# Fewer expert widths, the branch on TensorE alone, and layer 3 one token block at a time

## What was changed

The widths become 448 and 512, and only TensorE branches on them, around layers 1 and 2. ScalarE and VectorE always work on all 512 columns. Layer 3 lies behind the branch, takes always four blocks, and has the block as its outer loop: block 0 over all four weight units, then block 1 and so on. The transposes for the next expert's blocks 2 and 3 stand after blocks 0 and 1 of layer 3 instead of after units 12 and 13. ScalarE scales each block when it is done, and GpSimd scatters each block when it is scaled; before it waited for all four. The ring slots of layer 3's weights are released all at once.

```diff
-WIDTHS = tuple(range(CAP - P, CAP + 1, 32))
+WIDTHS = (CAP - P // 2, CAP)
...
-            no = eng.value_load(width_no[0:1, bass.ds(w, 1)], min_val=0, max_val=len(WIDTHS) - 1)
-
-            def choose(at):
-                if at == 0:
-                    layers(WIDTHS[0])
-                    return
-                with eng.If(no > at - 1):
-                    layers(WIDTHS[at])
-                with eng.Else():
-                    choose(at - 1)
-
-            choose(len(WIDTHS) - 1)
+            no = eng.value_load(width_no[0:1, bass.ds(w, 1)], min_val=0, max_val=1)
+            with eng.If(no > 0):
+                layers(WIDTHS[1])
+            with eng.Else():
+                layers(WIDTHS[0])
...
-                pool.wait_ge(y_ready, BLK * w + BLK)
-                pool.sem_inc(scatter_begins, 1)
                 for i in range(BLK):
+                    pool.wait_ge(y_ready, BLK * w + i + 1)
+                    pool.sem_inc(scatter_begins, 1)
                     pool.indirect_dma_start(sum_rows, bass.IndirectOffsetOnAxis(ap=idx[:, i:i + 1], axis=0), y_sb[:, i, :], None,
...
-                if AHEAD <= u < RING - 1:
-                    act.wait_ge(unit_used, (AHEAD - 1) * w + u - AHEAD + 1)
-                elif u == RING - 1:
+                if AHEAD <= u < RING:
                     act.wait_ge(y_done, BLK * w + BLK)
...
+                for m in range(2 * FK):
+                    n = 2 * FK * w + m
+                    act.wait_ge(h_done, n + 1)
+                    if m >= 2:
+                        act.wait_ge(h_ready, n - 1)
+                    nc.scalar.activation(h_full[:, m % 2, :], bank_h[m % 3][:, :], ACT.Silu)
+                    nc.scalar.activation(h_hi[m // FK][:, m % FK, :], bank_h[m % 3][:, :], ACT.Silu).then_inc(h_hi_ready, 1)
+                    if m >= FK or m % 2:
+                        unit(w, AHEAD + unit_of(m))
+                    if m in TURN_H:
+                        turned(w + 1, TURN_H.index(m))
+                for u in range(NU - 4, NU):
+                    unit(w, AHEAD + u)
+                act.wait_ge(cur_ready, w + 1)
+                for i in range(BLK):
+                    act.wait_ge(y_done, BLK * w + i + 1 + BLK)
+                    if i == 0:
+                        act.wait_ge(y_free, w + 1)
+                    nc.scalar.activation(y_sb[:, i, :], bank_y[i][:, :], ACT.Copy, scale=gate[:, i:i + 1]).then_inc(y_ready, 1)
+                    if i in TURN_Y:
+                        turned(w + 1, len(TURN_H) + TURN_Y.index(i))
...
+                for m in range(2 * FK):
+                    dve.wait_ge(h_hi_ready, 2 * FK * w + m + 1)
+                    v.tensor_tensor(h_lo[m // FK][:, m % FK, 0:CAP], h_full[:, m % 2, 0:CAP], h_hi[m // FK][:, m % FK, 0:CAP].bitcast(F32),
+                                    ALU.subtract).then_inc(h_ready, 1)
...
+                for u in range(NU - 4, NU):
+                    unit(w, AHEAD + u)
+                for i in range(len(TURN_Y)):
+                    turned(w + 1, len(TURN_H) + i)
...
-                    blocks = -(-width // P)
+
+                by_width(pe, w, layers)
+                for i in range(BLK):
+                    tok = slice(i * P, (i + 1) * P)
                     for u in range(12, NU):
-                        pe.wait_ge(unit_lo, NU * w + u + 1)
-                        for i in range(blocks):
-                            for c in range(2):
-                                k = 2 * (u - 12) + c
-                                if i == 0:
-                                    pe.wait_ge(h_ready, 2 * FK * w + FK + k + 1)
-                                at = slice(c * D, (c + 1) * D)
-                                tok = slice(i * P, min((i + 1) * P, width))
-                                last = three_pass(mm, bank_y[i][0:min(P, width - i * P), :], h_hi[1][:, k, tok], h_lo[1][:, k, tok], w_hi[:, u % RING, at], w_lo[:, u % RING, at],
-                                                  k == 0, k == FK - 1)
-                            if u == NU - 1:
-                                last.then_inc(y_done, 1 if i < blocks - 1 else BLK - i)
-                        if u < NU - 1:
-                            last.then_inc(unit_used, 1)
-                        if u in TURN_W:
-                            turn(w + 1, len(TURN_H) + TURN_W.index(u))
-
-                by_width(pe, w, layers)
+                        if i == 0:
+                            pe.wait_ge(unit_lo, NU * w + u + 1)
+                        for c in range(2):
+                            k = 2 * (u - 12) + c
+                            if i == 0:
+                                pe.wait_ge(h_ready, 2 * FK * w + FK + k + 1)
+                            at = slice(c * D, (c + 1) * D)
+                            last = three_pass(mm, bank_y[i][:, :], h_hi[1][:, k, tok], h_lo[1][:, k, tok], w_hi[:, u % RING, at], w_lo[:, u % RING, at],
+                                              k == 0, k == FK - 1)
+                    last.then_inc(y_done, 1)
+                    if i in TURN_Y:
+                        turn(w + 1, len(TURN_H) + TURN_Y.index(i))
```

More of the change, by code:

```diff
@@ L792, in build_experts @@
         unit_lo = sem("unit_lo")
-        unit_used = sem("unit_used")
         hot_ready = sem("hot_ready")
@@ L823, in build_experts @@
         TURN_H = (14, 15)
-        TURN_W = (12, 13)
+        TURN_Y = (0, 1)
         LAG = 2
@@ L954, in _ @@
             with act.Fori(0, items) as w:
[L955 to L968, removed]
-                        if u in TURN_W:
-                            turned(w + 1, len(TURN_H) + TURN_W.index(u))
-                    act.wait_ge(cur_ready, w + 1)
-                    blocks = -(-width // P)
-                    for i in range(blocks):
-                        act.wait_ge(y_done, BLK * w + i + 1 + BLK)
-                        if i == 0:
[L976 to L979, removed]
@@ L981, in _ @@
-                by_width(act, w, layers)
+                for m in range(2 * FK):
[9 more added lines that the diff above has]
+                        turned(w + 1, TURN_H.index(m))
@@ L1110, in _ @@
             then(v.tensor_scalar(width_f[:], count[0:1, :], float(WIDTHS[0]), None, ALU.is_gt))
-            for width in WIDTHS[1:-1]:
-                then(v.scalar_tensor_tensor(out=width_f[:], in0=count[0:1, :], scalar=float(width), in1=width_f[:], op0=ALU.is_gt, op1=ALU.add))
             v.tensor_copy(width_no[:, 0:E], width_f[:]).then_inc(tables_ready, 1)
@@ L1118, in _ @@
             with dve.Fori(0, items) as w:
[L1119 to L1141, removed]
@@ L1143, in _ @@
-                by_width(dve, w, layers)
+                for m in range(2 * FK):
+                    dve.wait_ge(h_hi_ready, 2 * FK * w + m + 1)
+                    v.tensor_tensor(h_lo[m // FK][:, m % FK, 0:CAP], h_full[:, m % 2, 0:CAP], h_hi[m // FK][:, m % FK, 0:CAP].bitcast(F32),
+                                    ALU.subtract).then_inc(h_ready, 1)
+                    if m >= FK or m % 2:
+                        unit(w, AHEAD + unit_of(m))
+                    if m == FK // 2:
+                        dve.wait_ge(y_free, w + 1)
+                        dve.wait_ge(list_step, 4 * w + 4)
+                        v.tensor_copy(idx[:], idx_next[:])
+                        v.tensor_copy(gate[:], gate_next[:]).then_inc(cur_ready, 1)
+                    if m < B:
+                        hot(w + 1, m)
+                    if m == B + LAG:
+                        dve.wait_ge(cur_ready, w + 1)
+                        make_list(w + 1)
+                    if m in TURN_H:
+                        turned(w + 1, TURN_H.index(m))
@@ L1172, in _ @@
             last.then_inc(pos_done, 1)
-            pe.sem_inc(unit_used, AHEAD - 1)
             pe.sem_inc(y_done, BLK)
```

## The program it belongs to

```python
router_probs = softmax(x @ router_w)
top_k_probs, top_k_idx = top_k(router_probs, 4)          # 4 of 8 experts per token
gates = scatter(top_k_probs / sum(top_k_probs))          # T x 8, zero where not routed
h1 = silu(einsum('th,ehi->eti', x, w1))                  # 512 -> 1024
h2 = silu(einsum('eti,eij->etj', h1, w2))                # 1024 -> 1024
out_e = einsum('etj,ejh->eth', h2, w3)                   # 1024 -> 512
out = einsum('eth,te->th', out_e, gates)
x = x + tanh(g_ffn) * out
```

## The kernel as it stood

| | before |
|---|---|
| median of 3 runs | 1480.2 us (1478.54 to 1481.13) |
| span of the profiled execution | 1475.4 us |
| its TensorE busy | 1281.9 us (87%) |
| its VectorE / ScalarE / GpSimd busy | 710.8 / 649.2 / 377.5 us |
| its last expert: last TensorE work to end of span | 1456.4 to 1475.4 us |

### One profiled run, no edit

The page is one execution under the profiler, slowest core; times in us unless marked ns, Lnnn a source line. Parts: engine busy times, 40 slices in busy tenths (PEclk is TensorE's granted clock), DMA queues, the critical chain, the costliest instruction groups (busy, mean ns, idle before and its releaser), DMA issues.

```text
span 1475.4 us, 19444 instructions
## 1 busy us (share of the span) xinstructions
PE 1281.9 (87%) x6060; PEld 1056.9 (72%) x6061; DVE 710.8 (48%) x1280; ACT 649.2 (44%) x1246; POOL 377.5 (26%) x356
## 2 busy tenths in 40 slices
PE   1698999999899989759989979879669999796994
PEld 1566876787587758638878869669469788695883
DVE  4777647756774776454324424333224433342441
ACT  2566556646665665224334333333234433332441
POOL 2655345426543644210110011101101110111011
PEclk9699999999999999759999989989879999898997
DMA  6120011002000000532442434434414533344242
GB/s 163 43 58 1 1 52 50 0 1 75 25 0 27 25 0 0 185 125 72 128 104 94 136 76 129 111 66 133 116 46 143 131 114 115 74 130 117 73 123 36
DMA packets 47373, 114.33 MB, mean 77 GB/s; under 512 B 6063, under 2 KB 15953, under 8 KB 47169
## 3 DMA queue, kind: packets, MB, share of 16 engines
q1 hardware_dynamic: 39681, 94.23, 20.5%
q0 software_dynamic: 7488, 17.83, 6.5%
HBM read 97.88 MB, written 14.16 MB: 76 GB/s over the span
## 4 chain that ended last, share of the span: by engine, by line
PE 49%; issue 7%; DVE 1%; POOL 1%; DMA 1%; ACTq 0%; ACT 0%; SPq 0%; DVEq 0%; POOLq 0%
PE bank_h L32 12%; PE bank_h L33 11%; PE bank_h L34 11%; PE bank_y L34 4%; PE bank_y L33 4%; PE bank_y L32 4%; PE bank_t L1181 2%; PE bank_t L1191 1%; PE bank_t L1151 1%; PE bank_h L1158 0%; POOL out_x L908 0%; DMA iota<-in_iota 0%; DMA xg<-xn_rows,idx_next 0%; PE bank_t L1198 0%; POOL xg L899 0%
## 5 line engine op out<-in xcount | busy, mean ns | idle before, releaser
L1122 DVE TENSOR_TENSOR h_lo<-h_full,h_hi 128x448 fp32r<-128x448 f32 (+3 forms) x128 | 82.2, 642 | 422.6 <-ACT h_hi L962 422.5
L961 ACT ACTIVATE h_full<-bank_h 128x448 f32<-128x448 f32 (+3 forms) x128 | 71.6, 559 | 308.1 <-PE bank_h L34 308.0
L32 PE MATMUL bank_h<-h_hi,w_hi 128*128 128x448 f32 (+3 forms) x512 | 193.2, 377 | 0.0
L33 PE MATMUL bank_h<-h_lo,w_hi 128*128 128x448 f32 (+3 forms) x512 | 190.5, 372 | 0.0
L34 PE MATMUL bank_h<-h_hi,w_lo 128*128 128x448 f32 (+3 forms) x512 | 190.4, 372 | 0.0
L1047 DVE TENSOR_TENSOR w_lo<-raw,w_hi 128x1024 fp32r<-128x1024 f32 x128 | 156.1, 1225 | 33.4 <-ACT w_hi L935 33.4
L32 PE MATMUL bank_h<-xT_hi,w_hi 128*128 128x448 f32 (+3 forms) x256 | 106.4, 416 | 70.3 <-issue 70.3
L899 POOL DMA_INDIRECT xg<-xn_rows,idx_next x36 | 38.4, 1065 | 417.4 <-DVE idx_next L1071 409.1
L935 ACT ACTIVATE w_hi<-raw 128x1024 fp32r<-128x1024 f32 x132 | 139.3, 1061 | 0.0
L250 POOL TENSOR_TENSOR turned<-turned,sin_q 128x448 f32<-128x448 f32 x96 | 120.1, 1267 | 71.2 <-ACT turned L331 71.2
L257 POOL TENSOR_TENSOR probs<-probs,rinv 112x375 f32<-112x375 f32 x128 | 103.5, 811 | 133.0 <-DVE rinv L439 133.0
(11 more groups left out here) (211 smaller groups left out, 2693.8 us busy)
## 6 DMA issues: line engine op xcount, KB each, us to landing
raw<-in_units SPq DMA_DIRECT2D x132, 512.0 KB, 3.5
wq_raw<-in_wq SPq DMA_DIRECT2D x16, 256.0 KB, 2.7
wo<-in_wo SPq DMA_DIRECT2D x16, 256.0 KB, 2.7
wc_raw<-in_wc SPq DMA_DIRECT2D x16, 192.0 KB, 2.7
acc<-in_x SPq DMA_DIRECT2D x4, 448.0 KB, 6.0
out_x<-acc SPq DMA_DIRECT2D x1, 1792.0 KB, 12.4
xn_rows<-xn SPq DMA_DIRECT2D x1, 1792.0 KB, 15.7
wqr<-in_wqr SPq DMA_DIRECT2D x16, 96.0 KB, 2.9
```

What stands on the lines that cost most here:

```text
L32: mm(out, lhs_hi, rhs_hi, start=first, stop=False)
L33: mm(out, lhs_hi, rhs_lo, start=False, stop=False)
L961: nc.scalar.activation(h_full[:, m % 2, 0:width], bank_h[m % 3][:, 0:width], ACT.Silu)
L1122: v.tensor_tensor(h_lo[m // FK][:, m % FK, 0:width], h_full[:, m % 2, 0:width], h_hi[m // FK][:, m % FK, 0:width].bitcast(F32), ALU.subtra ...
```

## Forecast, written ahead of the run

The prediction took TensorE as the limit, idle almost only at starts of experts. Its terms, -41 - 4 - 5.5 + 17 + 5.6 + 3 = -25 us, gave 1456 us, 8 times in 10 between 1436 and 1475 us.

## Timing with the edit

Faster: a run takes 5.1% less time than it did.

The changed kernel took 1402.4 us (median of 4 runs, 1401.74 to 1404.56), the kernel before 1479.4 us beside it. The ratio is 0.9485, 95% interval 0.9472 to 0.9499: 77 us less, three times what was forecast. The profiled execution has a span of 1400.4 us.

The account below looks back on a forecast made before the run.

Parts of the forecast that it names:

- About 79 us of idle time goes with branches around whole bodies: Expert stage, TensorE: seven issue stops at starts of experts, 67.9 us, and two waits for a one-hot table, 11.5 us.
- One jump per expert is left, at 4 to 5 us each, 38 us in all: TensorE, layers 1 and 2 or ahead of layer 3: price estimated from 16.0 us for about three jumps; gain 41 us.
- The low clock after stops gives back 4 us: TensorE after stops: clock stays low for a few microseconds each; fewer long stops give back about 4 us.
- The last scatters start early, -5.5 us: End of the kernel: last scatters, 1.57 us each with gaps, start during layer 3 rather than after it, minus 5.5 us.
- Columns 17 us, a fourth block 5.6 us, a wait of 3 us for weights in block 0: Added costs: wider experts in layers 1 and 2, 24 more layer 3 matmuls for one expert, earlier need of weight units.
- The strongest way to a slower kernel: the jumps keep costing what they did, 1498 us: TensorE: each remaining jump costs about 10 us, the 79 us stays, added columns show; slower by over 0.2% given 0.08.
- The one-hot table was late because VectorE and ScalarE branched as well, 11.5 us: Expert stage: TensorE's two waits for the table, whose VectorE and ScalarE sides had been branching, should go, 11.5 us.
- The sum: Whole kernel: -41 - 4 - 5.5 + 17 + 5.6 + 3 = -25 us, giving a predicted 1456 us.

## Looking back

### Why the prediction was wrong

The forecast was 1456 us (1436 to 1475); it was right that the kernel gets faster and missed the size by 54 us.

**The main cause of the outcome, 77 us less, is the length of TensorE's code inside the expert loop.** With five copies of the expert's body in the loop, TensorE stood still at most experts while code was fetched (2.6 to 2.9 us per 16 KB packet of instructions in the four long stops), and with two copies hardly at all: 66 packets for eight experts became 9. Three kernels show it. Cutting the list of widths from five to two and nothing else gave 1409.4 us instead of 1477.6. Adding two bodies to the changed kernel that are jumped over and never executed took it from 1402.4 to 1483.9 us. Five-way branches over short bodies, with every jump still made, left only the first expert's 2.4 us stop. The smaller part is the new end of layer 3: with its old order and the four scatters at the end put back the kernel took 1410.5 us, 8 us more. About 19 us of what the shorter list of widths brings belong to the five-way branches of ScalarE and VectorE: that much was gained when they alone stopped branching in the kernel before.

The length of the loop can be counted in matmuls, each of which is two instructions (weight load and matmul); waits and register work come on top and aren't counted. A body of layers 1 and 2 has 288 + 32 + 8 = 328 (products, token lists, transposes), layer 3 has 96 + 8 = 104, or 80 where only three blocks are computed. q8 is the queue that brings TensorE's instructions: its packets stayed at 73 in all when ScalarE's and VectorE's code got short. The packets below are those from 660 us on, and the stops are the issue stops at the starts of experts.

| loop | matmuls in its code | instructions for them | q8 packets | stops |
|---|---|---|---|---|
| five short bodies | 656 | 1312 | 5 | none but the first |
| changed | 760 | 1520 | 9 | none but the first |
| two widths, nothing else | 864 | 1728 | 23 | 4.9 us (2.5 us without the first) |
| changed + code never run | 1416 | 2832 | 66 | 57.2 us |
| changed, five widths | 1744 | 3488 | 70 | 48.8 us |
| before | 2136 | 4272 | 66 | 70.3 us |

The border lies between 1728 and 2832 instructions. By the Trainium skill, "Runtime: NRT & Kernel Launch", section "Instruction fetch mechanics", TensorE's instruction memory is 128 KiB, 2048 instructions, refilled in blocks of 16 KiB. The traces agree for TensorE: a packet of q8 holds 16 KB, and 2048 lies between 1728 and 2832. A packet of q14, whose number fell with the code of ScalarE and VectorE, holds 8 KB. The same section of the Trainium skill says that a taken branch to a target outside the current two pages forces a fetch before execution can go on. For TensorE the measurement decides otherwise: the changed kernel executes 864 of these instructions per expert, jumps back over 1520 at the end of each, and fetched 9 packets for eight experts.

The distance of a jump isn't the price either. In the kernel before with ScalarE and VectorE no longer branching, TensorE stood still for 10.5, 15.9 and 1.0 us ahead of three 448-wide experts that it reaches by the same compares; they followed experts of 480, 448 and 512 columns. Ahead of a 512-wide expert, whose body comes first in the loop, it stood for 0.8 us, although the jump back over the whole loop of 4272 instructions lies right before. How TensorE chooses what it keeps stays open.

Point by point:

- *About 79 us of idle time goes with branches around whole bodies.* Right, and all 79.4 us went. Which property of the branches made the stops was misread.
- *One jump per expert is left, at 4 to 5 us each, 38 us in all.* **This is the step that failed.** It divided one 16.0 us stop by three jumps and took the quotient for the price of any jump. The size may be right for a jump to code that isn't there: the long stops lie near multiples of 5.2 us. It was wrong to charge it in a loop of 1520 instructions, where the jumps cost nothing that the trace shows. A hint was in the traces: 73 and 131 packets on the instruction queues, of which 6 on q8 fell into the 16.0 us stop and 9 into the 26.3 us one. So -41 us should have been -79 us.
- *The low clock after stops gives back 4 us.* Too small: about 15.5 us by the granted clock behind six restarts (0.50 to 0.70), since no stop is left ahead of them.
- *The last scatters start early, -5.5 us.* Nearly right: 6.8 us by the tails of the two traces, and with the old order of layer 3 and the scatters put back the kernel took 1410.5 us instead of 1402.4.
- *Columns 17 us, a fourth block 5.6 us, a wait of 3 us for weights in block 0.* Right in size: the mean time per matmul at each width didn't move, and the wait is 3.1 us, once.
- *The strongest way to a slower kernel: the jumps keep costing what they did, 1498 us.* It didn't happen. The 1483.9 us with code that never runs comes near to it, with the columns of the changed kernel and a loop of 2832 instructions instead of 1520.
- *The one-hot table was late because VectorE and ScalarE branched as well, 11.5 us.* Right: taking the branches off these two engines alone in the kernel before gave 1459.0 us and ended these waits. TensorE's issue stops stayed at 68.5 us. Of the 19 us gained, 11.5 us are the waits, 1.8 us shorter issue stops, and about 5.5 us the low clock behind the waits.
- *The sum.* 1480.2 - 25 is 1455 us, not 1456; this changes nothing.

### What to carry to other kernels

Count the instructions in an engine's loop before adding a specialised copy of its body: here three more width classes on TensorE alone saved 17 us of columns, and the kernel was still 64 us slower (1466.4 instead of 1402.4 us). Code that is never run counts too: it cost 81.5 us. Stops labelled issue at the head of a loop, together with many packets on an instruction queue inside them, are the sign. If fine classes are wanted, branch around a short part of the body, since the jumps themselves were free. Whether that pays depends on the columns: with only four of sixteen tiles behind the branch the kernel took 1431.2 us, more than with two full classes.

### What the runs showed of the hardware

- In the four long stops of the kernel before, 16 KB on queue q8 went with 2.6 to 2.9 us of TensorE at rest (10.6 us and 4 packets, 16.0 and 6, 26.3 and 9, 11.5 and 4). The 40 packets that came while it worked stopped nothing.
- A loop of 1728 instructions for matmuls and weight loads repeats nearly without stops (2.5 us in seven experts). One of 2832 does not, even where 1312 of them never run (57.2 us in eight).
- With the same compares ahead of it, the stop before a 448-wide expert was 1.0, 10.5 or 15.9 us, depending on the width of the expert before.
- ScalarE's first step in each expert stood for 85.4 us in all with five bodies and for 5.4 us with two. The packets of q14 went from 131 to 43 with it. That the cause is the same as on TensorE wasn't shown by itself.
